# Score operands in 32-partition strips: one transposed score and one score of two heads issued as a pair

## The diff under test

The operands of each head move to a strip of 32 partitions of their own: 24 rows of split q or k, then two rows for the maximum. `k_rows` shrinks from one slot for each head, with zeros in the other heads' rows, to one slot for each group of four heads, and the memsets of the zeros go. A transposed score contracts over 26 rows of strip i, in place of 104 rows, and the score issued behind it over 24 rows of strip (i + 2) mod 4, in place of 96. A move of q and k takes eight DMAs in place of five. The maxima are turned as before, but emptied by ACT to a tile `max_rows` of their own, from which four more DMAs for each group take them to the strips; a transposed score of a new group waits for those DMAs. Three of the four turns of maxima come one step earlier. SP's list of moves is put in another order.

```diff
-QROWS = 3 * 4 * D
-MROWS = 8
+QROWS = 3 * D
+MROWS = 2
+STRIP = 32
-MAX_TURNED = {11: 1, 27: 2, 43: 3, 59: 4}
+MAX_TURNED = {10: 1, 26: 2, 43: 3, 58: 4}
-        k_rows = sb("k_rows", [P, H, N], F32R)
+        k_rows = sb("k_rows", [P, G, N], F32R)
+        max_rows = sb("max_rows", [4 * MROWS, 2, N], F32R)
 # SP
-                sp.dma_start(q_rows[0:QROWS, g, :].bitcast(F32), q_split[32 * g:32 * g + 32].bitcast(F32)).then_inc(kq_moved[g], 16)
                 for i in range(4):
                     h = 4 * g + i
-                    sp.dma_start(k_rows[24 * i:24 * i + 24, h, :].bitcast(F32), k_split[D * h:D * h + D].bitcast(F32)).then_inc(kq_moved[g], 16)
+                    strip = slice(STRIP * i, STRIP * i + QROWS)
+                    sp.dma_start(q_rows[strip, g, :].bitcast(F32), q_split[D * h:D * h + D].bitcast(F32)).then_inc(kq_moved[g], 16)
+                    sp.dma_start(k_rows[strip, g, :].bitcast(F32), k_split[D * h:D * h + D].bitcast(F32)).then_inc(kq_moved[g], 16)
+            def move_max(j, g):
+                wait_apart(sp, (emptied["act"], max_count(j, g)))
+                for i in range(4):
+                    rows = slice(STRIP * i + QROWS, STRIP * i + QROWS + MROWS)
+                    sp.dma_start(q_rows[rows, g, :].bitcast(F32),
+                                 max_rows[MROWS * i:MROWS * i + MROWS, g % 2, :].bitcast(F32)).then_inc(max_moved[g], 16)
             def body(b):
                 move_kq(b, 3)
                 move_o(b - 1, 3)
+                move_max(b, 1)
+                move_max(b, 2)
...
                 move_kq(b + 1, 0)
                 move_o(b, 0)
-                for g in (1, 2):
-                    move_kq(b + 1, g)
-                    move_o(b, g)
+                move_o(b, 1)
+                move_kq(b + 1, 1)
+                move_max(b, 3)
+                move_kq(b + 1, 2)
+                move_o(b, 2)
+                move_max(b + 1, 0)
 # PE, transposed_scores
                 if kt == 0 and i == 0:
-                    at = (b - 1, "max0") if g == 0 else (b, f"max{g}")
-                    wait(pe, emptied["act"], fill_count(*at, "act"))
+                    wait(pe, max_moved[g], 64 * (b + 1))
...
-                nc.tensor.matmul(sT_ps[:, sT_bank(u), :], k_rows[0:QROWS + MROWS, h, P * kt:P * kt + P],
-                                 q_rows[0:QROWS + MROWS, g, :], start=True, stop=True).then_inc(sT_done, 1)
+                strip = slice(STRIP * i, STRIP * i + QROWS + MROWS)
+                nc.tensor.matmul(sT_ps[:, sT_bank(u), :], k_rows[strip, g, P * kt:P * kt + P], q_rows[strip, g, :],
+                                 start=True, stop=True).then_inc(sT_done, 1)
 # PE, scores
-                nc.tensor.matmul(s_ps[:, i % 2, :], q_rows[0:QROWS, g, P * qt:P * qt + P],
-                                 k_rows[0:QROWS, 4 * g + i, :], start=True, stop=True).then_inc(s_done, 1)
+                i = (c + 2) % 4
+                strip = slice(STRIP * i, STRIP * i + QROWS)
+                nc.tensor.matmul(s_ps[:, c % 2, :], q_rows[strip, g, P * qt:P * qt + P], k_rows[strip, g, :],
+                                 start=True, stop=True).then_inc(s_done, 1)
 # ACT
-                empty(b, f"max{g}", q_rows[QROWS:QROWS + MROWS, g, :], rows=MROWS)
+                j = b + g // 4
+                wait(act, max_moved[(g - 2) % 4], 64 * (j + g % 4 // 2))
+                empty(b, f"max{g % 4}", max_rows[:, g % 2, :], rows=4 * MROWS)
```

More of the change, by code:

```diff
@@ L156, in build @@
         maxes = sb("maxes", [P, 2, NT, 4])
-        max_split = sb("max_split", [P, 2, NT, MROWS])
+        max_split = sb("max_split", [P, 2, NT, 4, MROWS])
         o_group = sb("o_group", [P, N])
@@ L184, in build @@
         zeros_dve = sem("zeros_dve")
-        zeros_pool = sem("zeros_pool")
         wT_turned = sem("wT_turned")
@@ L192, in build @@
         kq_moved = [sem(f"kq_moved{g}") for g in range(G)]
+        max_moved = [sem(f"max_moved{g}") for g in range(G)]
         o_moved = sem("o_moved")
@@ L275, in iterations, with max_count @@
                 body(b)
+        def max_count(j, g):
+            return fill_count(j - 1, "max0", "act") if g == 0 else fill_count(j, f"max{g}", "act")
         def score_tile(b, t):
@@ L300, in _ @@
             sp.wait_ge(consts_pool, 5)
-            sp.wait_ge(zeros_dve, 1)
-            sp.wait_ge(zeros_pool, 1)
             for i in range(4):
-                for row in (QROWS + i, QROWS + 4 + i):
-                    sp.dma_start(k_rows[row:row + 1].rearrange("p (g i) n -> p g i n", i=4)[:, :, i, :].bitcast(F32),
-                                 ones_row).then_inc(ones_placed, 16)
+                for row in range(STRIP * i + QROWS, STRIP * i + QROWS + MROWS):
+                    sp.dma_start(k_rows[row:row + 1, :, :].bitcast(F32), ones_row).then_inc(ones_placed, 16)
             def move_kq(j, g):
@@ L312, in move_kq @@
                 wait_apart(sp, (k_split_done, j + 1), (sT_done, (j - 1) * 64 + 16 * g + 16))
-                sp.dma_start(q_rows[0:QROWS, g, :].bitcast(F32), q_split[32 * g:32 * g + 32].bitcast(F32)).then_inc(kq_moved[g], 16)
                 for i in range(4):
                     h = 4 * g + i
-                    sp.dma_start(k_rows[24 * i:24 * i + 24, h, :].bitcast(F32), k_split[D * h:D * h + D].bitcast(F32)).then_inc(kq_moved[g], 16)
+                    strip = slice(STRIP * i, STRIP * i + QROWS)
+                    sp.dma_start(q_rows[strip, g, :].bitcast(F32), q_split[D * h:D * h + D].bitcast(F32)).then_inc(kq_moved[g], 16)
+                    sp.dma_start(k_rows[strip, g, :].bitcast(F32), k_split[D * h:D * h + D].bitcast(F32)).then_inc(kq_moved[g], 16)
+            def move_max(j, g):
+                if not valid(j):
+                    return
+                wait_apart(sp, (emptied["act"], max_count(j, g)))
[3 more added lines that the diff above has]
+                                 max_rows[MROWS * i:MROWS * i + MROWS, g % 2, :].bitcast(F32)).then_inc(max_moved[g], 16)
             def move_o(j, g):
@@ L402, in fill @@
                     turn_weights(u - WEIGHT_STEP, list(turned_weights())[u - WEIGHT_STEP][0])
-                if isinstance(b, int) and b == 0 and u == 59:
+                if isinstance(b, int) and b == 0 and u == 58:
                     pe.wait_ge(w_lo, TURNED + 1)
@@ L421, in fill @@
                         for k in range(NT):
-                            last = nc.tensor.transpose(bank[0:MROWS, P * k:P * k + P], max_split[:, g % 2, k, :], ident[:])
+                            last = nc.tensor.transpose(bank[0:4 * MROWS, P * k:P * k + P],
+                                                       max_split[:, g % 2, k, :, :].rearrange("p i m -> p (i m)"), ident[:])
                         last.then_inc(fill_done, 1)
@@ L467, in transposed_scores, with scores @@
             def transposed_scores(b, t, i):
-                g, kt, h, n = t // 4, t % 4, t // 4 * 4 + i, 64 * b + 4 * t + i
-                if isinstance(b, int) and b == 0 and n == 0:
+                g, kt, n = t // 4, t % 4, 64 * b + 4 * t + i
+                if isinstance(b, int) and b == 0 and t == 0 and i == 0:
                     pe.wait_ge(ones_placed, 16 * 8)
-                    pe.wait_ge(zeros_dve, 2)
+                    pe.wait_ge(zeros_dve, 1)
                 if kt == 0 and i == 0:
-                    at = (b - 1, "max0") if g == 0 else (b, f"max{g}")
-                    wait(pe, emptied["act"], fill_count(*at, "act"))
+                    wait(pe, max_moved[g], 64 * (b + 1))
                 u = 4 * t + i
                 wait(pe, exp_done, n + 1 - {53: 2, 54: 4, 55: 2, 56: 4}.get(u, 3))
-                nc.tensor.matmul(sT_ps[:, sT_bank(u), :], k_rows[0:QROWS + MROWS, h, P * kt:P * kt + P],
-                                 q_rows[0:QROWS + MROWS, g, :], start=True, stop=True).then_inc(sT_done, 1)
-            def scores(b, t, i):
+                strip = slice(STRIP * i, STRIP * i + QROWS + MROWS)
+                nc.tensor.matmul(sT_ps[:, sT_bank(u), :], k_rows[strip, g, P * kt:P * kt + P], q_rows[strip, g, :],
+                                 start=True, stop=True).then_inc(sT_done, 1)
+            def scores(b, t, c):
                 j, g, qt = score_tile(b, t)
@@ L485, in scores @@
                     return
-                if qt == 0 and i == 0:
-                    wait(pe, kq_moved[g], 80 * (j + 1))
-                wait(pe, max_done, 64 * j + 16 * g + 4 * qt + i - 1)
-                nc.tensor.matmul(s_ps[:, i % 2, :], q_rows[0:QROWS, g, P * qt:P * qt + P],
-                                 k_rows[0:QROWS, 4 * g + i, :], start=True, stop=True).then_inc(s_done, 1)
+                if qt == 0 and c == 0:
+                    wait(pe, kq_moved[g], 128 * (j + 1))
+                wait(pe, max_done, 64 * j + 16 * g + 4 * qt + c - 1)
+                i = (c + 2) % 4
+                strip = slice(STRIP * i, STRIP * i + QROWS)
```

(23 more changed lines are left out.)

## What the kernel has to compute

```python
def _L0_attn_ref(x, qkv_w, qkv_b, proj_w, proj_b):
    b, n, c = x.shape
    scale = (c // H) ** (-0.5)
    qkv = x @ qkv_w + qkv_b
    qkv = qkv.reshape(b, n, 3, H, D)
    q, k, v = jnp.moveaxis(qkv, 2, 0)
    attn = jnp.einsum('bnhd,bmhd->bhnm', q, k) * scale
    attn = jax.nn.softmax(attn, axis=-1)
    out = jnp.einsum('bhnm,bmhd->bnhd', attn, v).reshape(b, n, c)
    return out @ proj_w + proj_b

def _L0_ffn_ref(x, w1_w, w1_s, w2_w, w2_s, h1_w, h1_s, h2_w, h2_s, w3_w, w3_s):
    h = silu(_tlin(x, w1_w, w1_s)) * _tlin(x, w2_w, w2_s)     # _tlin: x @ w.T * s
    h = gelu(_tlin(h, h1_w, h1_s))
    h = gelu(_tlin(h, h2_w, h2_s))
    return _tlin(h, w3_w, w3_s)

x = x + _layernorm(_L0_attn_ref(_layernorm(x), ...))
x = x + _layernorm(_L0_ffn_ref(_layernorm(x), ...))
```

## Baseline

| | before |
|---|---|
| time, median of 3 runs | 1632.28 us (1631.87 to 1632.47) |
| span of the profiled execution | 1621.5 us |
| PE busy | 1471.1 us (91%) |
| PE weight loads busy | 910.5 us (56%) |
| DVE busy | 1212.0 us (75%) |
| ACT busy | 1021.5 us (63%) |
| POOL busy | 479.0 us (30%) |
| mean granted clock of PE | 0.976 |

### Its profile

The page is one execution under the profiler, slowest core; times in us unless marked ns, Lnnn a source line. Parts: engine busy times, 40 slices in busy tenths (PEclk is TensorE's granted clock), DMA queues, the critical chain, the costliest instruction groups (busy, mean ns, idle before and its releaser), DMA issues. The chain is left out here.

```text
span 1621.5 us, 24905 instructions
## 1 busy us (share of the span) xinstructions
PE 1471.1 (91%) x7100; PEld 910.5 (56%) x7100; DVE 1212.0 (75%) x2491; ACT 1021.5 (63%) x1642; POOL 479.0 (30%) x618
## 2 busy tenths in 40 slices
PE   3988999999999999999999999999999999998865
PEld 2444655665656566565656655565665656564543
DVE  4888778787878778687877868787787878777332
ACT  0545667676676767666666756667676666767432
POOL 3102223233333323333332323333232333312223
PEclk9999999999999999999999999999999999999977
DMA  5011102111110211111021111102111110100000
GB/s 132 17 37 31 35 20 43 23 40 24 35 29 19 49 23 39 25 38 21 19 49 23 39 23 35 26 19 49 23 39 26 41 25 24 34 15 20 14 1 13
DMA packets 52322, 50.06 MB, mean 31 GB/s; under 512 B 8720, under 2 KB 34704, under 8 KB 52272
## 3 DMA queue, kind: packets, MB, share of 16 engines
q1 hardware_dynamic: 52272, 49.45, 14.1%
HBM read 11.61 MB, written 4.19 MB: 10 GB/s over the span
## 5 line engine op out<-in xcount | busy, mean ns | idle before, releaser
L764 DVE TENSOR_REDUCE maxes<-s_ps 128x1 f32<-128x512 f32 x1024 | 693.4, 683 | 288.8 <-PE s_ps L489 285.1
L604 ACT ACTIVATE probs<-sT_ps 128x512 f32<-128x512 f32 x1024 | 592.7, 599 | 369.6 <-PE sT_ps L479 354.3
L479 PE MATMUL sT_ps<-q_rows,k_rows 104*128 104x512 f32 x1024 | 442.4, 432 | 13.5 <-ACT probs L604 13.5
L489 PE MATMUL s_ps<-k_rows,q_rows 96*128 96x512 f32 x1024 | 423.0, 415 | 21.5 <-DVE maxes L764 15.0
L479 PEld LDWEIGHTS sT_ps<-q_rows,k_rows 104*128 104x128 f32 x1024 | 195.5, 191 | 274.5 <-issue 164.0
L381 PE MATMUL fill_ps<-hid_a,h1T 128*128 128x512 f32 x768 | 240.5, 412 | 44.4 <-DVE hid_a L650 38.3
L501 PE MATMUL o_ps<-probs,v_cols 128*16 128x512 f32 x2048 | 277.1, 614 | 0.3
L381 PE MATMUL fill_ps<-hid_a,h2T 128*128 128x512 f32 x768 | 248.6, 406 | 6.3 <-ACT pre L524 4.7
L489 PEld LDWEIGHTS s_ps<-k_rows,q_rows 96*128 96x128 f32 x1024 | 199.1, 195 | 85.6 <-DVE maxes L764 50.5
L381 PEld LDWEIGHTS fill_ps<-hid_a,h1T 128*128 128x128 f32 x768 | 148.4, 197 | 85.8 <-DVE hid_a L650 44.6
L381 PEld LDWEIGHTS fill_ps<-hid_a,h2T 128*128 128x128 f32 x768 | 141.9, 190 | 39.1 <-ACT pre L524 7.3
(11 more groups left out here) (96 smaller groups left out, 1514.2 us busy)
## 6 DMA issues: line engine op xcount, KB each, us to landing
q_rows<-q_split SPq DMA_DIRECT2D x64, 192.0 KB
k_rows<-k_split SPq DMA_DIRECT2D x256, 48.0 KB
o_chan<-o_group SPq DMA_DIRECT2D x256, 32.0 KB
x_in<-in_L_attn_x SPq DMA_DIRECT2D x16, 256.0 KB, 2.7
x_res<-in_L_attn_x SPq DMA_DIRECT2D x16, 256.0 KB, 2.7
out_x<-y_out SPq DMA_DIRECT2D x16, 256.0 KB, 2.7
gated<-in_L_ffn_h_w SPq DMA_DIRECT2D x1, 1024.0 KB, 8.4
acts<-in_L_ffn_h_w SPq DMA_DIRECT2D x1, 1024.0 KB, 10.5
```

Of the source, the lines that this page charges most:

```text
L479: nc.tensor.matmul(sT_ps[:, sT_bank(u), :], k_rows[0:QROWS + MROWS, h, P * kt:P * kt + P], q_rows[0:QROWS + MROWS, g, :], start=True, stop ...
L489: nc.tensor.matmul(s_ps[:, i % 2, :], q_rows[0:QROWS, g, P * qt:P * qt + P], k_rows[0:QROWS, 4 * g + i, :], start=True, stop=True).then_in ...
L604: nc.scalar.activation(probs[:, t % 2, i, :], sT_ps[:, sT_bank(u), :], ACT.Exp, scale=SCALE).then_inc(exp_done, 1)
L764: nc.vector.reduce_max(maxes[:, g % 2, qt, i:i + 1], s_ps[:, i % 2, :], AX.X).then_inc(max_done, 1)
```

## Timing with the edit

Slower: a run takes 12.0% more time than it did.

| | before | after |
|---|---|---|
| time, median (lowest to highest) | 1632.38 us (1631.87 to 1633.86) | 1824.36 us (1819.23 to 1830.71) |
| ratio to before | | 1.120, 95% interval 1.117 to 1.124 |
| span of the profiled execution | 1621.5 us | 1823.4 us |
| PE busy | 1471.1 us (91%) | 1701.7 us (93%) |
| mean granted clock of PE | 0.976 | 0.878 |

The kernel is slower by 192 us, 12%; 1542 us had been forecast. All comparisons go by fast runs: one run of 1715.91 us further on, 1.6% above its twin, is told and not compared. First, parts 1 and 2 of the page of the kernel after: busy time of each engine, and the span in 40 slices.

The account below looks back on a forecast made before the run. The prediction took PE to bound the kernel where the change acts. From 1632 us it took 240 for overlapped scores, added 100 for passages and 50 for waits on DVE: 1542 us, range 1460 to 1640.

Parts of the forecast that it names:

- PE sets the time: Where the change acts, PE bounds the kernel: busy 90.3 us of a 95 us stretch, DVE 73.8, ACT 64.1.
- The two scores of a step overlap and save one slot of 0.23 us: A step's two scores, in different rows and PSUM banks, run together: 0.23 us less in each of 1024 steps, 240 us.
- One passage costs 0.1 us in each step: Going from strips to the full array and back costs one late weight load of 0.1 us a step, 100 us back.
- DVE's maxima stop PE for 50 us more: With two banks for scores, DVE's uneven work stops PE more often: 3 us a batch, 50 us.
- The extra DMAs for the maxima stay hidden: The extra DMAs for the maxima have about six steps of time and should stay hidden.
- The forecast's own way to a slower end: Strips cost 0.1 us both ways, 205 us, DVE and later maxima 60, against 240 saved: about 1660 us; slower had 0.17.

Follow-up runs that it names:

- one run of 1715.91 us: Second run of the kernel after with the low half of the last quarter of `hid_a` left out, so PE does not stop for it: 1715.91 us; first run 1689.14.

## Afterwards

### Why the forecast of 1542 us was wrong

The main cause: each step of the kernel now takes PE from the full array to strips of 32 rows and back. Each such passage costs about 0.2 us, and two in a step eat more than the slot of 0.23 us that the overlap of the two scores saves. And in the kernel with strips PE's clock stays at half for longer: 444 us of the 1823.4 us span are at half clock against 78 of 1621.5, span times (1 - mean clock) times 2. Over the whole execution the half clock costs about 180 us against 26 (an estimate: time at half clock less the time of the same sequences at full clock), some 150 of the 202 us between the two spans. With strips given up and all else of the change kept, the kernel took 1626.9 us, the time of the kernel before.

- **PE sets the time: right.** It was busy for 91% before and 93% after, and DVE and ACT only waited longer.
- **The two scores of a step overlap and save one slot of 0.23 us: right.** Of the 1024 pairs, 958 start within 0.01 us. With both put on one strip they started 0.34 us apart, and PE needed 16 us more a batch at full clock. The Trainium skill (TensorE: Matmul & The Clock Gate, Part 3) says that matmuls in distinct row groups run concurrently; the trace agrees.
- **One passage costs 0.1 us in each step: the first step that failed.** The forecast took it from one row before, where the first transposed score behind the outputs (probabilities times values, in column tiles of the array) is followed by the next product after 0.33 us and not 0.23, and charged the 0.1 us once in a step, 100 us in all. That row shows only half of a passage: the weight load starts with its own matmul, which then lasts 0.50 us and not 0.40. The other half lies ahead of it: the first product of the new shape starts 0.33 us behind a matmul of 0.40 and 0.43 behind one of 0.50, where it would be 0.23, as if it waited for the old one to run out. Together that is 0.2 us, twice in a step. A batch has 63 new ways out of the strips and 47 new ways in from other work, 110 x 0.2 = 22 us; the 16 pairs behind the outputs paid before as well and save 1.6 us there. By this estimate PE at full clock takes 22 - 1.6 - 64 x 0.23 = 5.7 us more a batch, and 87.9 to 92.9, 5.0 more, were measured. The Trainium skill (TensorEngine Tiling (Array Packing), Tiling Modes, Key Properties) says that a change of tiling mode, not of the tile alone, drains TensorE; the trace agrees, with about 0.2 us for each change.
- **The clock was no term of the sum: the second and larger failure.** The kernel before showed what was needed to ask: in one batch its clock fell to half at a stop of PE of 2.6 us and came back within 7 us. After, the fall behind a stop of 2.0 us at the same place lasted 20.5 us. In steady batches the half clock costs 10.1 us against 1.7.
- **DVE's maxima stop PE for 50 us more: failed, and the other way.** PE's idle time fell from 4.7 to 2.8 us a batch, as the slower PE gave DVE more time. It rose to 8.3 us, mostly waits for the maxima, in the kernel with two steps taken together, where PE is faster again.
- **The extra DMAs for the maxima stay hidden: right.** PE waited 0.5 us for them in the whole execution, and the kernel with them and without strips lost nothing.
- **The forecast's own way to a slower end,** 0.1 us on the way into the strips and again on the way out, had the direction, at half the price of a passage and without the clock: 1660 us against 1824.

That the passages are the cause was tested by taking more than half of them away, 48 in a batch in place of 110: with two steps' scores issued together and then two steps' fills the kernel took 1624.1 us, 200 less, while the same grouping made the kernel before 15 us slower. The clock went with them: at half clock for 6.8 us of a steady batch in place of 23.9. The stop and the strips work together: with only the stop taken away (the part of an operand that PE waits for was left out) the kernel with strips came down by 135 us to 1689.1 us, and the kernel before by 56 us to 1576.5 us.

Left open is what in the strips holds the clock down, the empty time of the passages or the few rows in use. With the same rows and 48 passages the clock mostly came back (mean 0.929 against 0.878), with the same rows and passages and no overlap it fell further, to 0.775; no run changed the rows alone. The two parts of a passage, the late weight load and the wait ahead of it, are read from the starts in the timeline; no run took one of them away.

### What to carry to other kernels

Before small products move to tiles of the array, count in program order how often the shape changes: each change cost about 0.2 us here, as much as one 512-column product, so a pair alone between full-array products gains nothing, and products of one shape belong together as far as PSUM banks and their readers allow. Make the clock a term of the sum: where the profile before shows half clock behind a stop, a change like this one can make those stretches longer and cost more there than in the products themselves.

### What the hardware showed that was not expected

- A strip product behind one of the full array has no weight load ahead of it: the load starts with the matmul (914.22 and 914.23), the matmul lasts 0.50 us, and its successor of another shape starts 0.43 us after it. Two products in the same strip are 0.34 us apart, against 0.23 in the full array.
- Four products in four strips and four banks started within 0.01 us, and the next full-array product 0.42 us after the last.
- The half clock lasted nothing, 3.4 or 6.8 us at a stop of PE in the steady batches of the full-array kernel, 20.5 us in those of the kernel with strips, and up to 61 us where the overlap was missing. That last kernel spent 1062 of 2355.9 us at half clock while its PE counted as busy for 96% of the span: a busy PE in the profile is not one that keeps its clock.
